# A two-layer graph network: edges laid out in six runs, features summed in column strips, ranks from sums of three

### What does this kernel compute?

```python
# x: 3125 nodes x 128; 53125 edges, sorted by dst; edge_attr_128: 53125 x 128
msgs = x[dst] * edge_weight[:, None]
x = layernorm(x + segment_sum(msgs, src, 3125) @ W0)
agg = segment_sum(edge_attr_128, dst, 3125)
h = concat([x, agg, u], 1)
h = LN(relu(h @ W1 + b1)) * g1 + be1
h = LN(relu(h @ W2 + b2)) * g2 + be2
x = layernorm(x + h @ W3 + b3)
```

### What does the change do?

Edges of a window are laid out as six runs ("chunks") of 384 consecutive edges; within a run, partition p has three edges. As the edges are sorted by target, a run's targets lie in a known range of columns (LOW to HIGH); the one-hot of the nodes is built for these columns only. It becomes the stationary operand, in strips of 32 columns, each to its own 32 partitions of the PSUM bank, and the features are the moving operand; the sum is transposed afterwards. The numbers of the edges are loaded in rows of 384, converted on ScalarE and transposed on TensorE, in four parts (windows 0, 1 to 6, 7 to 15, 16 to 24). TensorE sums the bucket one-hots of three edges, the scan runs over these sums, and the ranks are the scan minus later edges of the three. One-hots and scans are issued up to two windows ahead. `x` is loaded in five pieces.

```diff
-PART_ENDS = [1, 7, TILES]
-ON_ACT = 11
+PART_ENDS = [1, 7, 16, TILES]
+QUAD = 32
+CHUNKS = 6
+LOW = (0, 0, 0, 32, 64, 96)
+HIGH = (32, 64, 96, 128, 128, 128)
+ON_ACT = (0, 1, 2)
+ON_DVE = (3, 4, 5)
+THREE = J // CHUNKS
+AHEAD = 2
+STRIPS = [[(c, k) for c in range(CHUNKS) if LOW[c] <= q * QUAD < HIGH[c] for k in range(THREE)] for q in range(QUADS)]
+BY_TURN = [(q, i) for i in range(max(map(len, STRIPS))) for q in range(QUADS) if i < len(STRIPS[q])]
...
 # ScalarE
-                for j in range(ON_ACT):
-                    i = nc.scalar.activation(distance[:, j, :], node_no_f, ACT.Abs, scale=-1.0,
-                                             bias=lo1_now[p][:, j:j + 1])
+                for c in ON_ACT:
+                    wide = HIGH[c] - LOW[c]
+                    for k in range(THREE):
+                        j, at = c * THREE + k, AT[c] + k * wide
+                        i = nc.scalar.activation(distance[:, at:at + wide], number[:, LOW[c]:HIGH[c]], ACT.Abs, scale=-1.0,
+                                                 bias=lo1_now[p][:, j:j + 1])
...
-                nc.scalar.activation(cols(agg1, g), agg1_ps[p][:, 0:W], ACT.Copy).then_inc(s["agg1"], 1)
+                nc.scalar.activation(agg1_rows[p][:], agg1_ps[p][0:W, 0:D], ACT.Copy).then_inc(s["agg1_rows"], 1)
+            def keep_turned(g, p):
+                act.wait_ge(s["agg1_turned"], g + 1)
+                nc.scalar.activation(cols(agg1, g), agg1_ps[p][:, D:D + W], ACT.Copy).then_inc(s["agg1"], 1)
...
 # VectorE, set_one_hot and set_count
-                TT(in_set[p][:].rearrange("p (b j) c -> p b (j c)", j=J), one.to_broadcast([P, B, J * 2]), bucket_no[:],
+                TT(in_set[p][:].rearrange("p j (b c) -> p j b c", c=2),
+                   one.unsqueeze(2).to_broadcast([P, J, B // 2, 2]),
+                   bucket_no[:].rearrange("p (b c) -> p b c", c=2).unsqueeze(1).to_broadcast([P, J, B // 2, 2]),
                    ALU.is_equal).then_inc(s["in_set"], 1)
...
                 nc.vector.tensor_tensor_scan(
-                    count[p][:].rearrange("p b j -> p (b j)"), scan_mask[:].rearrange("p b j -> p (b j)"),
-                    in_set[p][:, :, 0], 0.0, ALU.mult, ALU.add).then_inc(s["count"], 1)
+                    count[p][:].rearrange("p b i -> p (b i)"), scan_mask[:].rearrange("p b i -> p (b i)"),
+                    sums_ps[:, 0:B * JT], 0.0, ALU.mult, ALU.add).then_inc(s["count"], 1)
...
 # VectorE, window_step
-                nc.vector.tensor_reduce(rank, own_count[:].rearrange("p b j -> p j b"), AX.X, ALU.max) \
-                    .then_inc(s["rank"], 1)
+                nc.vector.tensor_reduce(rank, own_count[:], AX.X, ALU.max).then_inc(s["rank"], 1)
...
-                TT(at_node[p][:, ON_ACT:J, :], node_no_f.unsqueeze(1).to_broadcast([P, J - ON_ACT, W]),
-                   cols(dst_lo1, g)[:, ON_ACT:J].unsqueeze(2).to_broadcast([P, J - ON_ACT, W]), ALU.is_equal) \
-                    .then_inc(s["at_node"], 1)
+                for c in ON_DVE:
+                    wide = HIGH[c] - LOW[c]
+                    i = TT(at_node[p][:, AT[c]:AT[c] + THREE * wide].rearrange("p (k n) -> p k n", k=THREE),
+                           number[:, LOW[c]:HIGH[c]].unsqueeze(1).to_broadcast([P, THREE, wide]),
+                           cols(dst_lo1, g)[:, c * THREE:(c + 1) * THREE].unsqueeze(2).to_broadcast([P, THREE, wide]),
+                           ALU.is_equal)
+                i.then_inc(s["at_node"], 1)
...
 # TensorE
+            def sum_threes(g, p):
+                pe.wait_ge(s["in_set"], g + 1)
+                wait_count(pe, s["count"], g)
+                to = sums_ps[:, 0:B * JT].rearrange("p (b i) -> p i b", i=JT)
+                by_three = in_set[p][:].rearrange("p (i k) b -> p i k b", k=THREE)
+                for k in range(THREE):
+                    i = MM(to, ident16[:], by_three[:, :, k, :], start=(k == 0), stop=(k == THREE - 1))
+                i.then_inc(s["sums_in"], 1)
...
-                MM(to, before[:], count[p][:, :, J - 1:J].to_broadcast([P, B, J]), start=True, stop=False)
-                MM(to, ident16[:], count[p][:], start=False, stop=True).then_inc(s["base"], 1)
+                MM(whole, before[:], count[p][:, :, JT - 1:JT].to_broadcast([P, B, J]), start=True, stop=False)
+                MM(whole.rearrange("p b (i k) -> p b i k", k=THREE), ident16[:],
+                   count[p][:].unsqueeze(3).to_broadcast([P, B, JT, THREE]), start=False, stop=False)
+                MM(by_three[:, :, 0:2, :], minus16[:], of[:, :, 2:3, :].to_broadcast([P, JT, 2, B]), start=False, stop=False)
+                MM(by_three[:, :, 0, :], minus16[:], of[:, :, 1, :], start=False, stop=True).then_inc(s["base"], 1)
...
-                for j in range(J):
-                    i = MM(agg1_ps[p][:, 0:W], attr[k][:, j * D:(j + 1) * D], at_node[p][:, j, :],
-                           start=(j == 0), stop=(j == J - 1))
+                for q, i in BY_TURN:
+                    c, three = STRIPS[q][i]
+                    wide = HIGH[c] - LOW[c]
+                    at, j = AT[c] + three * wide + q * QUAD - LOW[c], c * THREE + three
+                    i = MM(agg1_ps[p][q * QUAD:(q + 1) * QUAD, 0:D], at_node[p][:, at:at + QUAD],
+                           attr[k][:, j * D:(j + 1) * D], start=(i == 0), stop=(i == len(STRIPS[q]) - 1))
                 i.then_inc(s["agg1_mm"], 1)
+                if not first:
+                    turn_sums(g - 1, 1 - p)
```

More of the change, by code:

```diff
@@ L59 @@
 FJ = ROW // TILES
-assert PART_ENDS[0] == 1 and PART_ENDS[1] <= FIRST and (TILES - FIRST) % RING == 0
+THREE = J // CHUNKS
+AHEAD = 2
+JT = CHUNKS
+AT = [THREE * sum(HIGH[d] - LOW[d] for d in range(c)) for c in range(CHUNKS)]
+NODES = THREE * sum(HIGH[c] - LOW[c] for c in range(CHUNKS))
+ACT_NODES = AT[ON_DVE[0]]
+assert ON_ACT + ON_DVE == tuple(range(CHUNKS)) and PART_ENDS[-2] <= FIRST
+STRIPS = [[(c, k) for c in range(CHUNKS) if LOW[c] <= q * QUAD < HIGH[c] for k in range(THREE)] for q in range(QUADS)]
+BY_TURN = [(q, i) for i in range(max(map(len, STRIPS))) for q in range(QUADS) if i < len(STRIPS[q])]
+assert PART_ENDS[0] == 1 and (TILES - FIRST) % RING == 0
 assert TILES * W == N_NODES and W * ROW == N_EDGES and FJ * TILES == ROW and NS * SAMPLE == ROW
@@ L96, in gnn @@
         before = sb("before", [P, P], F16)
-        ident, ident16 = sb("ident", [P, P]), sb("ident16", [P, P], F16)
+        ident, ident16, minus16 = sb("ident", [P, P]), sb("ident16", [P, P], F16), sb("minus16", [P, P], F16)
         dst_all = sb("dst_all", [W, ROW], I32)
-        win_dst = sb("win_dst", [P, TILES, J], I32)
-        win_src = sb("win_src", [P, TILES, J], I32)
-        win_w = sb("win_w", [P, TILES, J])
+        first_rows = [sb(f"first_{n}", [P, J], t) for n, t in (("dst", I32), ("src", I32), ("w", F32))]
+        rows_in = [[sb(f"{n}_rows{i}", [CHUNKS * (PART_ENDS[i + 1] - PART_ENDS[i]), CHUNK], t)
+                    for n, t in (("dst", I32), ("src", I32), ("w", F32))] for i in range(len(PART_ENDS) - 1)]
+        low_no, high_no = sb("low_no", [P, J], F16), sb("high_no", [P, J], F16)
         x_sb = sb("x_sb", [W, TILES, D])
@@ L160, in gnn @@
         at_rank = [carve(P, [J // 2, P * 2], F16).rearrange("p h (r c) -> p h r c", c=2) for _ in range(PAIR)]
-        values = [carve(P, [J, B * FIELDS], F16) for _ in range(PAIR)]
-        at_node = [carve(P, [J, W]) for _ in range(PAIR)]
-        distance = carve(P, [ON_ACT, W])
+        values = [carve(P, [J, FIELDS * B], F16) for _ in range(PAIR)]
+        at_node = [carve(P, [NODES]) for _ in range(PAIR)]
+        distance = carve(P, [ACT_NODES])
         assert (TILES - 1) % RING == 0
@@ L182, in gnn @@
         gen_at_src, gen_at_dst = carve(W, [FJ, W]), carve(W, [FJ, W])
-        in_set = [sb(f"in_set{i}", [P, B * J, 2], F16) for i in range(PAIR)]
-        count = [sb(f"count{i}", [P, B, J], F16) for i in range(PAIR)]
-        own_count = sb("own_count", [P, B, J], F16)
+        in_set = [sb(f"in_set{i}", [P, J, B], F16) for i in range(PAIR)]
+        count = [sb(f"count{i}", [P, B, JT], F16) for i in range(PAIR)]
+        own_count = sb("own_count", [P, J, B], F16)
         records = sb("records", [P, TILES, FIELDS, SLOTS, 2], F16)
@@ L198, in gnn @@
         flag = sb("flag", [1, 1], I32)
+        agg1_rows = [sb(f"agg1_rows{i}", [W, D]) for i in range(PAIR)]
         agg1_own = sb("agg1_own", [D, W])
@@ L222, in gnn @@
         names = """iota number rank_no ones before ident zeroed eps dst_in sampled below below_n start_sum start_f start bucket_end node_no
-            x_in weights_in u_rep ones_bf row_mm row row_steps setup checked in_set count base own_count rank at_rank values at_node lo1_now distance at_node_act
-            rec_mm agg1_mm records agg1 cover cover_sum flag_f flag
+            x_in weights_in u_rep ones_bf row_mm row row_steps setup checked rows_f rows_turned in_set sums_in count base minus own_count rank at_rank values at_node lo1_now distance at_node_act
```

(137 more changed lines are left out.)

160 lines of the change are left out of this document (88 added, 72 removed).

### What did one profiled run look like?

The page is one execution under the profiler, slowest core; times in us unless marked ns, Lnnn a source line. Parts: engine busy times, 40 slices in busy tenths (PEclk is TensorE's granted clock), DMA queues, the critical chain, the costliest instruction groups (busy, mean ns, idle before and its releaser), DMA issues.

```text
span 482.8 us, 12599 instructions
## 1 busy us (share of the span) xinstructions
PE 418.2 (87%) x4338; PEld 393.9 (82%) x4338; DVE 416.7 (86%) x657; ACT 321.2 (67%) x873; POOL 56.0 (12%) x77
## 2 busy tenths in 40 slices
PE   0639883989988888799999999999999999999943
PEld 0529782978878787699999999999999999999931
DVE  4599999999999999999988888988898898888133
ACT  2285838588888886255676667776667777666731
POOL 5444510000000000693000000000000000000000
PEclk9978995899999999899999999999999999999965
DMA  4466735755555520000000000000000000000000
GB/s 120 109 215 191 229 109 176 278 198 188 195 195 195 195 98 0 1 1 2 2 7 7 7 7 8 9 9 7 7 7 7 7 12 7 7 7 7 7 12 17
DMA packets 17725, 34.52 MB, mean 72 GB/s; under 512 B 6794, under 2 KB 14484, under 8 KB 14484
## 3 DMA queue, kind: packets, MB, share of 16 engines
q1 hardware_dynamic: 15940, 33.53, 20.5%
q0 software_dynamic: 1312, 0.38, 0.7%
q10 hardware_dynamic: 432, 0.03, 0.1%
HBM read 32.33 MB, written 1.60 MB: 70 GB/s over the span
## 4 chain that ended last, share of the span: by engine, by line
PE 58%; DVE 28%; issue 9%; DMA 2%; ACT 1%; DVEq 1%; POOLq 1%; POOL 0%
PE bank L981 30%; PE bank L971 15%; DVE count L674 5%; DVE arena L715 4%; DVE rank_all L700 4%; DVE arena L712 4%; PE bank L1025 3%; DVE own_count L691 2%; PE bank L922 2%; PE bank L990 2%; PE bank L1002 1%; PE bank L1022 1%; PE bank L1023 1%; PE bank L1020 1%; DMA dst_all<-in_dst 1%
## 5 line engine op out<-in xcount | busy, mean ns | idle before, releaser
L981 PE MATMUL bank<-arena,x_sb 125*128 125x125 f32 x1250 | 160.4, 279 | 0.0
L981 PEld LDWEIGHTS bank<-arena,x_sb 125*128 125x128 f32 x1250 | 147.2, 192 | 2.7
L513 ACT ACTIVATE arena<-bank 125x500 f32<-125x500 f32 (+1 forms) x175 | 94.4, 546 | 68.5 <-PE bank L971 36.6
L922 PE MATMUL bank<-arena 128*128 128x125 f32 x900 | 111.5, 285 | 0.7
L922 PEld LDWEIGHTS bank<-arena 128*128 128x128 f32 x900 | 107.4, 199 | 2.6 <-issue 1.7
L747 DVE TENSOR_TENSOR arena<-arena,records 128x3328 f16<-128x3328 f16 x50 | 95.3, 1907 | 0.0
L971 PE MATMUL bank<-arena 128*128 128x125 f16 x1300 | 85.1, 220 | 3.1 <-DVE arena L747 3.1
L461 ACT ACTIVATE arena<-number,lo_now 128x125 f32<-128x125 f32 x275 | 82.4, 386 | 0.8
L971 PEld LDWEIGHTS bank<-arena 128*128 128x128 f16 x1300 | 79.6, 99 | 3.8 <-issue 3.2
L742 DVE TENSOR_TENSOR arena<-records,node_no 128x3328 f16<-128x3328 f16 x25 | 48.4, 1935 | 3.9 <-issue 3.3
L738 DVE TENSOR_TENSOR arena<-records,node_no 128x3328 f16<-128x3328 f16 x25 | 47.8, 1913 | 0.0
(11 more groups left out here) (117 smaller groups left out, 438.4 us busy)
## 6 DMA issues: line engine op xcount, KB each, us to landing
arena<-in_edge_attr SPq DMA_DIRECT2D x25, 1152.0 KB, 5.2
x_sb<-in_x SPq DMA_DIRECT2D x1, 1562.5 KB
out<-result SPq DMA_DIRECT2D x25, 62.5 KB
win_src<-in_src SPq DMA_DIRECT2D x24, 9.0 KB, 2.9
win_w<-in_edge_weight POOLq DMA_DIRECT2D x24, 9.0 KB, 2.6
win_dst<-in_dst POOLq DMA_DIRECT2D x17, 9.0 KB, 3.5
dst_all<-in_dst SPq DMA_DIRECT2D x1, 207.5 KB
w_sb<-in_L_gnn_W SPq DMA_DIRECT2D x2, 64.0 KB
```

The source lines that it names most:

```text
L513: nc.scalar.activation(adj[k][:, 0:n], adj_ps[k][0:W, 0:n], ACT.Copy).then_inc(s["adj"], 1)
L922: i = MM(agg1_ps[p][:, 0:W], attr[k][:, j * D:(j + 1) * D], at_node[p][:, j, :], start=(j == 0), stop=(j == J - 1))
L981: i = MM(agg0_ps[p][:, 0:W], x_sb[:, slot, :], adj[ORDER[p][q]][:, c * W:(c + 1) * W], start=(slot == 0), stop=(slot == TILES - 1))
```

### What were the times without the change?

| | before |
|---|---|
| time, median of 3 | 483.32 us |
| the profiled execution | 484.41 us, span 482.8 us |
| TensorE busy | 418.2 us (87%) |
| VectorE busy | 416.7 us (86%) |
| ScalarE busy | 321.2 us (67%) |
| GpSimd busy | 56.0 us (12%) |
| mean granted TensorE clock | 0.951 |

### What did the forecast say?

VectorE was taken to bound the window loop until TensorE binds. 24 windows times 1.1 us save 26 us, preparations and start about cancel, the second half is unchanged: 483.3 - 26 = 457 us, range 440 to 474.

### What happened to the run time?

New time over old: 0.9695, so faster.

| | before | after |
|---|---|---|
| time, median | 483.17 us | 468.43 us (467.61 to 469.12) |
| span of the profiled execution | 482.8 us | 467.4 us |
| TensorE busy | 418.2 us | 405.8 us |
| VectorE busy | 416.7 us | 389.8 us |
| ScalarE busy | 321.2 us | 287.4 us |

The ratio is 0.9695, 95% interval 0.967 to 0.972: 14.7 us faster, where 26 were forecast. The time lies inside the forecast range of 440 to 474 us.

What follows compares the result with a forecast made beforehand.

Steps and rivals of the forecast that it cites:

- VectorE sets the pace, what leaves it is gained directly: Loop over 25 windows: VectorE is busy all 40 of 40 us; work leaving it is gained until TensorE binds.
- The period of 6.3 us: Loop before the change: each VectorE operation occurs 13 times in 80 us, so a window takes about 6.3 us.
- The new lengths on VectorE: Per window: scan about 0.45 us, maximum over buckets 0.62, one-hot of buckets 0.38, one-hot of nodes 0.80.
- The sum of 4.8 us for a window: VectorE's window after the four shorter operations: together about 1.5 us less, giving 4.8 us.
- TensorE is the doubt; both come out close: TensorE per window: feature sums 2.5 to 3.5 us, rank sums 1.4, records 1.0; about 5 to 6, close to VectorE.
- 5.2 us a window, 26 us in all: Window time taken with both engines close: 5.2 us; 24 windows times 1.1 us saved are 26 us.
- The preparations cost 3 us more, the start gains as much: Four preparations, doubled field writes and transposes: perhaps 3 us more; the start gains about as much from few large reads.
- The strongest way to the other side: Feature sums: strips not overlapped, 72 records 8.5 us, window about 11, time near 595 us; chance of slower 0.11.

### Why the time fell by 15 us and not by 26

**Main cause.** In the first half VectorE set the pace: before the change it worked for all 40 of 40 us, its operations one behind the other, so what leaves it is gained. A window went from 6.33 us to 5.25 (written out, 16 intervals) and 5.43 (in the loop, 7 intervals, two of them 0.1 longer): 16 times 1.08 and 7 times 0.90 are 23.5 us. The largest piece is the scan over sums of three, 0.48 us for 156 elements instead of 1.12 for 468. With the scan over all 18 edges and its products on TensorE put back, the window took 0.65 us more and the kernel 485.05 us, above the 483.2 of before. The maximum over adjacent elements (0.99 to 0.62 us), the half as long bucket one-hot (0.64 to 0.40) and the narrower node one-hot (1.06 to 0.89 start to end) are the rest, read from the two traces; none of these was isolated by a run.

**What was given back.** Of the 23.5 us some 8 are lost, nearly all at the borders of the parts in which the edge numbers are prepared. Over the plain period the intervals between window 1 and 24 hold 10.5 us before and 18.7 after:

- VectorE's own work for preparations and checks: 12.9 us now, two preparations of 4.45 and two checks of 2.0, against 9.0 before (one interval longer by 10.4, its neighbour shorter by 1.4). The check has seven operations in place of four.
- Slow windows: 5.8 us now, against 1.5 before (0.7 and 0.8, where VectorE waited for the rank sums). TensorE waits while VectorE prepares or checks, is granted the lower clock (0.50 from 116.6 to 118.3 us), and its slow sums of three hold up the scan. Behind the borders this is 4.5 us, in window 2 it is 1.1, and 0.2 lie in the loop.

With filler products in these gaps, at the borders though not before window 2, the granted clock in the stretch behind the last preparation was 1.00 instead of 0.84, the windows after the two preparations were back at 5.25 us, and the kernel took 466.03 us. With the sums of three issued ahead of the records, these windows and window 2 took 5.02 us. 23.5 minus 8.2 is 15.3; the spans differ by 15.4.

**Step by step.**

- "VectorE sets the pace, what leaves it is gained directly": right as to the mechanism; both runs that made its operations longer grew by as much. The gain was not the whole of what left, though. The four operations are 1.42 us shorter in sum and the window written out is 1.08 shorter. Of the missing 0.34 us the sums of three explain 0.23, as the window took 5.02 us with them issued earlier; the other 0.1 is the end of the row, below.
- The period of 6.3 us was right (6.33), though 13 occurrences in 80 us, from which it was read, alone give 6.2.
- The new lengths on VectorE were 0.45, 0.62, 0.38 and 0.80 us in the forecast and 0.48, 0.62, 0.40 and 0.89 in the trace. The sum of 4.8 us for a window was nevertheless too low. Even with the scan's wait taken away the window was 5.02 us. One missed term is the end of the row: the next bucket one-hot may start only when VectorE's own multiplication that reads its buffer (`values`) is finished, so these two no longer overlap (1.16 us start to start written out and 1.27 in the loop, 1.04 before).
- "TensorE is the doubt; both come out close": the worry was put in the wrong place. The feature sums took 2.17 us, less than the 2.5 to 3.5 allowed, since strips do run side by side: with the products issued strip after strip, 72 records cost 95 ns each instead of 31, VectorE waited for TensorE, the window took 9.2 us and the kernel 553.5. So it is the overlap of the strips that left room for the rank sums. In the changed kernel TensorE is busy for 33.3 of 38 us of the loop and its total work does not set the window; its order adds to it. The sums of three stand behind the record products, which wait for the ranks, and the next scan waits for the sums. With the sums ahead of the records the kernel took 459.61 us, 8.8 less, by nothing but this order.
- "5.2 us a window, 26 us in all": 5.25 and 5.43 were measured, 23.5 us in all. A small miss, and partly luck: 5.2 was chosen between 4.8 for VectorE and 5 to 6 for TensorE, while the measured 5.25 is VectorE's row with a wait for TensorE's order in it.
- "The preparations cost 3 us more, the start gains as much": this is the step that failed. VectorE's own work there cost 3.9 us more, near the 3 of the forecast. But the slow windows behind it, 4.3 us more than before, were in no term, and the start gained nothing: the first one-hot of window 1 starts at 26.36 us, at 26.19 before. Together 8.2 us where nothing was forecast; the other 2.5 of the missing 11 are the window.
- The strongest way to the other side, strips that don't overlap, did not happen; its price was set at 595 us and the run that forced it took 553.5, as a record there costs 95 and not 119 ns.

The Trainium skill, "TensorEngine Tiling (Array Packing)", section Theoretical Speedup, states a speedup of up to 4x where the small dimension is at most 32; here this is the 32 stationary columns. The runs agree in kind: taking strips by turns made a record 3.1 times cheaper.

### What carries over to other kernels?

When an engine is busy all the time in a stage, shorten its longest operation by moving the arithmetic to an engine with gaps, but issue the helping products where the helper would wait anyway: here the same three products a few instructions earlier were worth 8.8 us. Price the stage's borders by the whole interval between two equal operations, not by the operations alone: here a pause of 3.8 us on TensorE also made the next window slow. Small products on different column strips should alternate; grouped by strip they cost three times as much here.

### What did the runs show of the hardware that was not expected?

- A multiplication on VectorE of 128x468 from PSUM that writes f16 elements 36 bytes apart took 2.16 us, the same one with adjacent elements 0.64. Reading them 36 bytes apart cost less: the maximum took 0.96 instead of 0.61. The Trainium skill, "SBUF — State Buffer", section "Door 1: The DMA port swizzle", states lines of 16 bytes and a penalty for each access that goes to a new line; the runs agree in direction.
- A scan of 468 elements took 1.13 us from PSUM in f32 and 1.12 from SBUF in f16, so source and type made no difference here. One of 156 took 0.48 us; from the two lengths follow about 2.1 ns an element and 0.15 us fixed, an estimate.
- After a wait of 3.8 us, and again after one of 2.1 us a little later, TensorE's record products took 1.74 us instead of 1.00, at a granted clock of 0.50. The lower clock did not last: the feature sums that follow took 2.35 us in both, against 2.17 at full clock. Even so the window behind such a wait was 0.6 to 1.4 us longer, as the lower clock falls on the short products that the scan waits for.
